# A convolution of three taps: six products for four outputs in place of four for two

## The diff under test

Groups of four outputs are made from six products, so each product has 256 columns for the 1024 tokens of a core and not 512. The banded matrix now gives six combinations for each group of four; the windows hold 8 groups (the first) or 31. A step holds eight K chunks and a block four steps. ScalarE makes multiples of the taps (4, 4 and 2 times), VectorE three sums of 2048 elements. Two products share a bank, a block uses three banks, and the combination of a block's products takes two instructions on ScalarE and eight on VectorE. The two evictions of each bank in the input transform become one. The heads' weights get slots of their own.

```diff
-WP = 57
+QW = 31
+Q0 = 8
+XROWS = 4 * (Q0 + QW * (NW - 2)) + 128
+NPT = 6
+BW = NPT * QW
+PSC = 2.0 / 15.0
...
-CJ = 8
+CJ = 4
+JD = DC // CJ
+JE = JD * 128
 RAW_SLOTS = 4
+HW_SLOTS = 4
 SUM_SLOTS = 3
...
+def quads_of(w):
+    return (0, Q0) if w == 0 else (Q0 + QW * (w - 1), QW)
+def rows_of(w):
+    return 48 if w == 0 else 128
...
+    def conv_bank(cc, m):
+        return B[3 * (cc % 2) + m // 2][:, (m % 2) * 256:(m % 2 + 1) * 256]
+    def conv_pair(cc, m):
+        return B[3 * (cc % 2) + m // 2][:, :]
...
-                    i = pe.matmul(bank[:, q * 4 * WP:q * 4 * WP + 4 * n],
+                    i = pe.matmul(bank[:, q * BW:q * BW + NPT * n],
...
-                for m, src in ((0, w4[:, 0]), (3, w4[:, 1]), (1, u4[:, 0]), (2, u4[:, 1])):
-                    if m == 1:
-                        pe.wait_ge(S["gs"], n + 1)
-                    for d in range(4):
-                        dc = j * 4 + d
-                        i = pe.matmul(bank[m][:, :], src[:, d, :], vt[:, m, dc, :],
-                                      start=(dc == 0), stop=(dc == DC - 1))
+                for m, src in ((0, w3[:, 1]), (1, w3[:, 0]), (2, u4[:, 0]), (3, u4[:, 1]),
+                               (4, u4[:, 2]), (5, u4[:, 3])):
+                    if m == 2:
+                        pe.wait_ge(S["gs"], 2 * n + 1)
+                    elif m == 4:
+                        pe.wait_ge(S["gs"], 2 * n + 2)
+                    for d in range(JD):
+                        dc = j * JD + d
+                        i = pe.matmul(conv_bank(cc, m), src[:, d * 128:(d + 1) * 128], vt[:, m, dc, :],
+                                      start=(dc == 0 and m % 2 == 0), stop=(dc == DC - 1), skip_group_check=True)
...
+    def transform_copy(copy, w, k):
+        q0, n = quads_of(w)
+        return copy(vt[:, :, 2 * k:2 * k + 2, q0:q0 + n].rearrange("p i c t -> p c i t"),
+                    B[k % 8][:, 0:2 * BW].rearrange("p (c x) -> p c x", c=2)[:, :, 0:NPT * n]
+                    .rearrange("p c (i t) -> p c i t", i=NPT))
...
     def v_sums(ve, n):
...
+        odd = w3[:, 2:3, :].broadcast_to([128, 2, JE])
...
+        ve.wait_ge(S["gs_m"], 3 * n + 2)
+        ve.tensor_tensor(u4[:, 2:4, :], u4[:, 2:4, :], w3[:, 0:2, :], op=ALU.add).then_inc(S["gs_u"], 1)
         ve.wait_ge(S["gs_u"], n + 1)
+        ve.wait_ge(S["gs_m"], 3 * n + 3)
+        ve.tensor_tensor(u4[:, 0:2, :], u4[:, 2:4, :], odd, op=ALU.add).then_inc(S["gs"], 1)
+        ve.wait_ge(S["gs"], 2 * n + 1)
+        ve.tensor_tensor(u4[:, 2:4, :], u4[:, 2:4, :], odd, op=ALU.subtract).then_inc(S["gs"], 1)
+
+    def v_conv_halves(ve, cc):
+        ve.wait_ge(S["cv_t"], 2 * cc + 2)
+        ve.scalar_tensor_tensor(ysum[:, :], conv_pair(cc, 4), PSC, ydif[:, :],
+                                op0=ALU.mult, op1=ALU.add).then_inc(S["cv_s"], 1)
+        ve.wait_ge(S["cv_s"], 2 * cc + 1)
+        ve.scalar_tensor_tensor(ydif[:, :], conv_pair(cc, 4), -PSC, ydif[:, :],
+                                op0=ALU.mult, op1=ALU.add).then_inc(S["cv_s"], 1)
 
     def v_conv_out(ve, cc):
...
+        s1, s2, d1, d2 = ysum[:, 0:256], ysum[:, 256:512], ydif[:, 0:256], ydif[:, 256:512]
+        ve.scalar_tensor_tensor(y[:, 2, :], s1, 0.5, s2, op0=ALU.mult, op1=ALU.add).then_inc(S["cv_z"], 1)
...
+        ve.scalar_tensor_tensor(y[:, 3, :], d1, 0.25, yend[:, 256:512], op0=ALU.mult, op1=ALU.add).then_inc(S["cv_z"], 1)
 
     def v_conv(ve):
         for cc in range(CC3):
             for j in range(CJ):
                 v_sums(ve, cc * CJ + j)
-                if j == 2 and cc > 0:
+                if cc > 0 and j == 1:
+                    v_conv_halves(ve, cc - 1)
+                if cc > 0 and j == 2:
                     v_conv_out(ve, cc - 1)
...
+    def s_multiples(sc, n):
+        w3, u4 = raw[n % RAW_SLOTS], gsum[n % SUM_SLOTS]
+        sc.wait_ge(RS[n % RAW_SLOTS], 16 * (n // RAW_SLOTS + 1))
+        if n >= SUM_SLOTS:
+            sc.wait_ge(S["conv"], n - SUM_SLOTS + 1)
+        sc.mul(u4[:, 2, :], w3[:, 1, :], 4.0).then_inc(S["gs_m"], 1)
+        sc.mul(u4[:, 3, :], w3[:, 0, :], 4.0).then_inc(S["gs_m"], 1)
+        sc.mul(w3[:, 2, :], w3[:, 2, :], 2.0).then_inc(S["gs_m"], 1)
+
+    def s_conv_out(sc, cc):
...
+        sc.activation(ydif[:, :], conv_pair(cc, 2), AF.Identity, bias=cbias[:, cc:cc + 1],
+                      scale=PSC).then_inc(S["cv_t"], 1)
+        sc.activation(yend[:, :], conv_pair(cc, 0), AF.Identity, bias=cbias[:, CC3 + cc:CC3 + cc + 1]
+                      ).then_inc(S["cv_t"], 1)
+
     def s_conv(sc):
...
+            for j in range(CJ):
+                s_multiples(sc, cc * CJ + j)
+                if cc > 0 and j == 1:
+                    s_conv_out(sc, cc - 1)
+        s_conv_out(sc, CC3 - 1)
```

More of the change, by code:

```diff
@@ L64 @@
 O_SUM = 192512
-O_T = 198656
+O_RAWS = (180224, 98304, 104448, 110592)
+O_SUMS = (116736, 186368, 194560)
+O_T = 124928
 POOL = 202752
@@ L107, in build_nc @@
     lcon = nc.dram_tensor("lcon", [128, 2400], BF16, kind="ExternalInput").ap()
-    band_in = nc.dram_tensor("band", [128, 4 * WP + 128], BF16, kind="ExternalInput").ap()
+    band_in = nc.dram_tensor("band", [128, BW + 128], BF16, kind="ExternalInput").ap()
     biasb_in = nc.dram_tensor("biasb", [128, 64], F32, kind="ExternalInput").ap()
@@ L121, in build_nc @@
     biasb = sb("biasbuf", [128, 64], F32)
-    band = sb("bandbuf", [128, 4 * WP + 128], BF16)
+    band = sb("bandbuf", [128, BW + 128], BF16)
+    cbias = sb("cbias", [128, 2 * CC3], F32)
     id_b = sb("id_b", [128, 128], BF16)
@@ L138, in carve @@
         return nc.alloc_sbuf_tensor_at(name, shape, dtype, offset=pool_base + off).ap()
-    vt = carve("vt", O_V, [128, 4 * DC * 512], BF16).rearrange("p (i c t) -> p i c t", i=4, c=DC)
+    vt = carve("vt", O_V, [128, NPT * DC * 256], BF16).rearrange("p (i c t) -> p i c t", i=NPT, c=DC)
     xq = carve("xq", O_X, [128, 8 * 1024], BF16).rearrange("p (c t) -> p c t", t=1024)
@@ L147, in build_nc @@
     xb = [carve(f"xb{i}", O_X + 32768 + i * 8192, [128, D], BF16) for i in range(2)]
[L148 to L151, removed]
+    raw = [carve(f"raw{i}", O_RAWS[i], [128, 3 * JE], BF16).rearrange("p (g e) -> p g e", g=3)
+           for i in range(RAW_SLOTS)]
+    gsum = [carve(f"gsum{i}", O_SUMS[i], [128, 4 * JE], BF16).rearrange("p (g e) -> p g e", g=4)
+            for i in range(SUM_SLOTS)]
+    ysum = carve("ysum", O_T, [128, 512], F32)
+    ydif = carve("ydif", O_T + 2048, [128, 512], F32)
+    yend = carve("yend", O_T + 4096, [128, 512], F32)
+    hw = [carve(f"hw{i}", O_RAW + i * 3072, [128, 1024], BF16) for i in range(HW_SLOTS)]
     qh = carve("qh", 0, [128, 8 * 1024], BF16).rearrange("p (c t) -> p c t", t=1024)
@@ L157, in build_nc @@
     pj = carve("pj", 65536, [128, 64 * 512], BF16).rearrange("p (f k c) -> p f k c", f=8, k=8)
-    hw = [carve(f"hw{i}", O_RAW + i * 3072, [128, 1024], BF16) for i in range(RAW_SLOTS)]
     pb3 = [carve(f"pb3{i}", O_RAW + i * 3072 + 2048, [128, 512], BF16) for i in range(4)]
@@ L222, in build_nc @@
     BT = [b.bitcast(BF16) for b in B]
-    names = ("gp a_bn a_ag a_va a_sd a_ri a_nm a_ap a_mm a_ea a_ed gs_u gs_p gs conv cv_t cv_a cv_y cv_z "
+    names = ("gp cb a_bn a_ag a_va a_sd a_ri a_nm a_ap a_mm a_ea a_ed gs_m gs_u gs conv cv_t cv_s cv_u cv_z "
              "cg cge vg vge pbu pbc sc mx ex rc pn pt ptc av avc wog woe "
@@ L232, in build_nc @@
     RS = [es.enter_context(nc.semaphore(f"sem_raw{i}")) for i in range(RAW_SLOTS)]
+    HW = [es.enter_context(nc.semaphore(f"sem_hw{i}")) for i in range(HW_SLOTS)]
     VS = es.enter_context(nc.semaphore("sem_wv"))
@@ L262, in head_of @@
         return 2 * (s % 8) + s // 8
+    def conv_bank(cc, m):
+        return B[3 * (cc % 2) + m // 2][:, (m % 2) * 256:(m % 2 + 1) * 256]
+    def conv_pair(cc, m):
+        return B[3 * (cc % 2) + m // 2][:, :]
+    HB = (B[6], B[7], B[0], B[1])
     def pe_input_transform(pe):
@@ L267, in pe_input_transform @@
         for w in range(NW):
-            p0, n = pairs_of(w)
-            rows = 2 * n + 2
+            q0, n = quads_of(w)
+            rows = 4 * n + 2
             pe.wait_ge(S["a_ap"], w + 1)
@@ L280, in pe_input_transform @@
                     dc = 2 * k + q
-                    i = pe.matmul(bank[:, q * 4 * WP:q * 4 * WP + 4 * n],
+                    i = pe.matmul(bank[:, q * BW:q * BW + NPT * n],
                                   xb[w % 2][0:rows, dc * 128:(dc + 1) * 128],
-                                  band[0:rows, 0:4 * WP].rearrange("p (i t) -> p i t", t=WP)[:, :, 0:n],
+                                  band[0:rows, 0:BW].rearrange("p (i t) -> p i t", t=QW)[:, :, 0:n],
                                   start=True, stop=True)
@@ L310, in pe_heads @@
         for pr in range(2):
-            pe.wait_ge(S["cv_z"], 8 * (pr + 1))
-            pe.wait_ge(S["cv_y"], 8 * (pr + 1))
+            pe.wait_ge(S["cv_z"], 32 * (pr + 1))
             for hc in range(8):
                 c = pr * 8 + hc
-                n = N_CONV + c
```

(132 more changed lines are left out.)

17 lines of the change are left out of this document (3 added, 14 removed).

## What the kernel has to compute

```python
x = x + layernorm(attn(layernorm(x)))
x = x + layernorm(ffn(layernorm(x)))

def attn(inputs):                       # inputs (2, 4096, 4096), conv_w (3, 4096, 3072)
    x = lax.conv_general_dilated(inputs, conv_w, window_strides=(1,), padding='SAME', ...) + conv_b
    q, k, v = jnp.split(x, 3, axis=-1)  # 1024 channels each
    ...                                 # heads, attention in blocks of 128, output projections
```

## The kernel as it stood

| | before |
|---|---|
| time, median of three runs | 4621.06 us |
| span of the profiled execution, slowest core | 4616.3 us |
| spans of the eight cores | 4606.9 to 4616.3 us |
| TensorE matmul busy | 4354.7 us (94%) |
| TensorE weight load busy | 1986.9 us (43%) |
| VectorE busy | 1848.0 us (40%) |
| ScalarE busy | 545.5 us (12%) |
| share of line 305 (the convolution's matmuls) in the chain that ended last | 14% |
| line 281 (the input transform's matmuls) in that chain | 1% |

### Its profile

The page is one execution under the profiler, slowest core; times in us unless marked ns, Lnnn a source line. Parts: engine busy times, 40 slices in busy tenths (PEclk is TensorE's granted clock), DMA queues, the critical chain, the costliest instruction groups (busy, mean ns, idle before and its releaser), DMA issues.

```text
span 4616.3 us, 57129 instructions; the slowest of 8 cores (4606.9 to 4616.3 us)
## 1 busy us (share of the span) xinstructions
PE 4354.7 (94%) x20743; PEld 1986.9 (43%) x21157; DVE 1848.0 (40%) x3523; ACT 545.5 (12%) x1089; POOL 4.2 (0%) x11
## 2 busy tenths in 40 slices
PE   3899999889999999999999999999899999999994
PEld 2444444444444444444444444444344444344442
DVE  5444444559655554554555555555200000101002
ACT  5200000346001010010010010010000000000001
POOL 0000000000000000000000000000000000000000
PEclk7899999999999999999999999999999999999997
DMA  5233333437344444444444444444656555676654
GB/s 184 79 114 114 116 113 114 133 113 240 123 137 140 144 142 134 143 143 137 141 146 134 143 143 134 143 142 137 202 169 169 166 169 163 175 217 181 180 151 171
DMA packets 255181, 685.82 MB, mean 149 GB/s; under 512 B 25398, under 2 KB 33718, under 8 KB 244022
## 3 DMA queue, kind: packets, MB, share of 16 engines
q1 hardware_dynamic: 241484, 641.29, 46.6%
q10 hardware_dynamic: 13424, 40.85, 2.5%
HBM read 625.94 MB, written 56.10 MB: 148 GB/s over the span
## 4 chain that ended last, share of the span: by engine, by line
PE 90%; DMA 4%; DVE 3%; issue 2%; ACT 1%; SPq 0%; DVEq 0%; POOLq 0%; another core or an unknown queue 0%; ACTq 0%
PE bank L517 26%; PE bank L569 24%; PE bank L305 14%; PE bank L491 7%; PE bank L502 6%; PE bank L496 6%; DMA hring<-dn_s 3%; PE bank L458 2%; DVE st L633 1%; PE bank L389 1%; PE bank L325 1%; PE bank L524 1%; PE bank L281 1%; DMA hw<-qk_s 1%; DMA xw<-xs 0%
## 5 line engine op out<-in xcount | busy, mean ns | idle before, releaser
L517 PE MATMUL bank<-xln,usb 128*128 128x512 bf16 x5390 | 1195.8, 379 | 7.3 <-DVE usb L903 1.3
L517 PEld LDWEIGHTS bank<-xln,usb 128*128 128x128 bf16 x5504 | 538.5, 98 | 650.9 <-issue 1.8
L569 PE MATMUL bank<-hid1g,hring 128*128 128x512 bf16 x2692 | 606.5, 380 | 24.0 <-DMA hring<-dn_s 20.9
L569 PE MATMUL bank<-hid0g,hring 128*128 128x512 bf16 x2693 | 603.1, 380 | 15.0 <-DMA hring<-dn_s 12.0
L971 DVE COPY ffn<-bank 128x512 bf16<-128x512 bf16 x64 | 27.2, 424 | 1126.2 <-PE bank L589 1126.2
L569 PEld LDWEIGHTS bank<-hid1g,hring 128*128 128x128 bf16 x2752 | 267.1, 98 | 344.6 <-issue 33.7
L569 PEld LDWEIGHTS bank<-hid0g,hring 128*128 128x128 bf16 x2752 | 267.4, 98 | 332.3 <-issue 18.4
L305 PE MATMUL bank<-vt,raw 128*128 128x512 bf16 x1504 | 361.2, 380 | 4.0 <-DVE gsum L650 2.4
L305 PE MATMUL bank<-vt,gsum 128*128 128x512 bf16 x1506 | 360.4, 379 | 1.6
L901 DVE TENSOR_TENSOR usb<-rawb 128x512 bf16<-128x512 bf16 x344 | 145.5, 423 | 477.6 <-DMA rawb<-gu_s 296.2
L491 PE MATMUL bank<-sx,rawa 128*128 128x512 bf16 x1344 | 322.8, 380 | 3.9 <-DVE sx L801 1.9
(11 more groups left out here) (133 smaller groups left out, 2685.6 us busy)
## 6 DMA issues: line engine op xcount, KB each, us to landing
hring<-dn_s SPq DMA_DIRECT2D x640, 256.0 KB, 2.8
rawb<-gu_s SPq DMA_DIRECT2D x258, 512.0 KB, 3.7
rawa<-gu_s SPq DMA_DIRECT2D x172, 512.0 KB, 5.0
raw<-conv_s SPq DMA_DIRECT2D x192, 384.0 KB, 3.3
rawb<-gu_s SPq DMA_DIRECT2D x86, 544.0 KB, 5.3
hid_d<-hstage ACTq DMA_DIRECT2D x43, 512.0 KB, 2.7
xw<-xs SPq DMA_DIRECT2D x9, 2048.0 KB, 10.4
xh<-xs SPq DMA_DIRECT2D x16, 1024.0 KB, 8.5
```

Of the source, the lines that this page charges most:

```text
L517: m = pe.matmul(bank[:, :], u2(n, quad)[:, k * 128:(k + 1) * 128], rhs[:, 4 * i + k, :], start=(i == 0 and k == 0), stop=False)
L569: i = pe.matmul(B[dc % 2][:, :], w[:, ti * 128:(ti + 1) * 128], hch(t, k), start=(k == 0), stop=False)
```

## Timing with the edit

New time over old: 0.9626, so faster.

The changed kernel takes 4456.03 us (median of five runs) beside 4623.12 us for the kernel before (median of five as well); the ratio is 0.9626, with a 95% interval of 0.9599 to 0.9654. The ratio leaves out the runs in which the cores of a die had a lower granted clock and took longer, which leaves three of the changed kernel's five, 4450.15 to 4456.03 us.

A forecast was written before the change was run, and what follows sets the result against it. The prediction took TensorE to bound the convolution, its matmuls' distance following their columns. From 4621 us it took 163 for the convolution and 14 for the input stage, added 3: 4447 us, predicted as 4450, range 4420 to 4520.

The forecast's parts named there:

- The products: Convolution on TensorE: 4608 matmuls of 256 columns at 0.109 us each, half of 217 ns, make 502 us.
- barely fits: Convolution: the weight load beside each matmul, busy for 98 ns, still fits in the matmul's 108.5 ns, barely.
- The saving of the stage: Convolution: fewer columns save about 163 us, all of it on the path that sets the end.
- VectorE was forecast at 18.2 us in a block of 20.9: Convolution: sums 14.4 us, halves and outputs 3.8 us per block of output channels; fits, with little to spare.
- The sums of 2048 elements: Convolution on VectorE: about 1.2 us each, twelve in a block make 14.4 us.
- the six outputs: Combination of a block's products on VectorE: six outputs of 0.4 us each.
- The strongest way to slower: VectorE sums with repeated operand at 2292 ns: kernel near 4700 us, or 4600 with two of three slow; slower 0.04.
- The input stage: Ten larger ScalarE evictions a window take about 4.1 us, not 5.12; with a shorter first load, 14 us saved.
- The longer last combination: End of the convolution: the longer combination of the last block gives back 2 or 3 us.

## Review

### Why the prediction was right

The forecast was 4450 us, and the kernel takes 4456.03 us. The main cause is the number of columns that TensorE streams in the convolution: 4608 matmuls of 256 columns are three quarters of 3072 of 512, and the stage shrank from 664.7 us to 507.1 us, 157.6 of the 161.0 us by which the traced core became faster. That columns alone set it is shown by two runs with the sums and multiples left out: at 256 columns a matmul left every 108.9 ns, as in the changed kernel (108.8 ns), and the stage took 503.0 us; at 192 columns one left every 83.1 ns and the stage took 384.2 us.

Step by step:

- The products were forecast at 109 ns each, half of the 217 ns of 512 columns, and 502 us. In the trace of the changed kernel 4592 of them stand in the chain of waits as one piece of 502.9 us. The weight load beside a matmul has a record of 98 ns; that it "barely fits" was too careful, since with 192 columns the matmuls follow one another in 83 ns with a load each. By the Trainium skill, "TensorE: Matmul & The Clock Gate", section Back-to-back issue gap, a matmul alone needs its columns at 2.4 GHz and a fixed 2.5 ns, by estimate 109.2 ns for 256 columns; the trace agrees with 108.8 ns. The same section has another figure for matmuls with a weight load each, about 131 ns at 512 columns, and that the trace of the kernel before does not bear out: it shows 215.5 ns.
- The saving of the stage was forecast at 163 us and came out at 157.6 us. (Its own terms, 666.9 us for the products before and 502 for those after, make 165.) The sum left out the start: TensorE's first 16 matmuls need only the taps, but the next wait for ScalarE's multiples and two sums, a chain that starts behind ScalarE's last eviction. Without sums and multiples the stage is 4.1 us shorter. Of this 2.5 us is the wait itself; most of the rest is the granted clock, which was at 0.50 behind the wait and cost some 1.4 us.
- VectorE was forecast at 18.2 us in a block of 20.9 and is busy for 89.5% of it, 18.7 us. The sums of 2048 elements took 1225 to 1231 ns (forecast 1.2 us); the six outputs were forecast at 0.4 us each, and the four that write every fourth element have records of 727 to 784 ns. The forecast left out VectorE's waits for its own results: by it 2.7 us of a block were free, and some 1.1 us were. That the margin is thin was right: with the multiples moved from ScalarE to VectorE, which adds 4.0 us to its block, the blocks took 23.84 us and not 20.96, the chain of waits in mid-stage ran through VectorE alone, and the kernel took 4508.05 us. With each sum and each multiple split in two, the kernel took 4482.08 us and TensorE waited 30.6 us for sums; there the loads of the taps and ScalarE are on the chain as well. The larger steps and ScalarE's part are thus worth about 26 and 52 us (the second from one run), and belong to the change as much as the algorithm does.
- The strongest way to slower, sums at the slow rate of 2292 ns because one operand is repeated, did not come about: the repeated operand is repeated over whole rows of 1024, and such a sum takes 1225 ns, like the one without repetition. The attention's product, from which the slow rate was taken, still takes 2292 ns; it differs in two things, one value repeated over 128 neighbours and an operand in f32 (`rinv`), and no run tells which of them slows it. By the Trainium skill, "VectorE: DVE Perf Modes", section The perf-mode tier table, a sum of two bf16 tensors in SBUF runs at most at two elements a cycle, 1224 ns for 2048, and an operation of one tensor and a constant at four. The trace agrees on both: 1225 ns, and some 420 ns for a multiple of 1024 where a sum of that size takes 684.
- The input stage was forecast 14 us shorter, by ScalarE's evictions in every window, and is 11.3 us shorter. The size is near, but the path was another one. The evictions of a window did fall from 5.12 to 3.84 us, but in the middle windows the chain of waits leaves them after the first one or two and goes on through 16 of TensorE's small matmuls (3.21 us before, 2.65 after), VectorE's evictions and VectorE's statistics, for which ScalarE then idles (5.2 us before, 5.7 after). The windows follow one another in 14.1 us where it was 14.9. Of the 11.3 us the first window's earlier start makes 1.6, the windows between 7.6, and 2.1 the last one, behind which TensorE does wait for all of ScalarE's evictions.
- The longer last combination was forecast to give back 2 or 3 us; the heads take 2.8 us longer. No run tests this by itself, but the chain of waits bears it out. In the trace of the changed kernel it goes from the last output of the combination over a memset on GpSimd that waits for it, and over small transfers that wait for the memset, to a load of the heads' weights that is issued behind them and for which TensorE waits:

```profile
647.93 0.77 DVE xv L701
648.80 1.83 POOLq L1425
653.37 8.17 DMA hw<-qk_s
```

  The combination ends 6.2 us after the heads' first matmul, where it was 3.8 before, and TensorE's first wait for such a load takes 5.3 us where it was 3.2.
- The down products' 6.4 us weren't forecast. Their cause stays open. They lie in code that stayed as it was, and between traces of kernels that are alike behind the convolution everything from the heads to the end differs by up to 9.5 us.

### What to carry to other kernels

Where TensorE is busy without a gap and the distance of its matmuls follows their columns, an algorithm with fewer columns pays nearly in full (157.6 of 163 us here), as long as the work that it puts on other engines stays under the new and shorter block; count that work against the block after the change, not before. Count with it the engine's waits for its own results, which left 1.1 us of a block of 20.96 free where the busy time alone left 2.2. With so little to spare the size of the instructions decides: splitting the sums and multiples in two cost 26 us of a gain of 167 us. Look also at what the first step has to wait for: here it cost 4 us once, a third of it in clock. Weight loads could be left out of the sum for matmuls down to 192 columns: they hid behind all of them here. Fewer columns were not tried.

### What the runs showed of the hardware that was not expected

- Matmuls of 192 columns with a weight load each follow one another in 83.1 ns, less than the 98 ns of a weight load's record.
- VectorE's instructions of 256 elements from f32 to f32 have records of 412 to 454 ns; those that write bf16 to every fourth element have 727 to 784 ns, and they start 0.52 to 0.58 us apart where the next one starts 0.37 us after one that writes f32 in a row. VectorE's timeline of after shows both (start, duration, instruction; the first two write the strided outputs):

```profile
419.44 0.73 DVE L691 SCALAR_TENSOR_TENSOR xk<-ysum 128x256 bf16<-128x256 f32 x1
419.96 0.79 DVE L693 SCALAR_TENSOR_TENSOR xk<-ydif 128x256 bf16<-128x256 f32 x1
420.54 0.46 DVE L695 SCALAR_TENSOR_TENSOR ysum<-ysum 128x256 f32<-128x256 f32 x1
420.91 0.41 DVE L697 SCALAR_TENSOR_TENSOR ydif<-ydif 128x256 f32<-128x256 f32 x1
421.45 0.74 DVE L699 SCALAR_TENSOR_TENSOR xk<-ysum,yend 128x256 bf16<-128x256 f32 x1
```

- A bf16 operand that is repeated over rows of 1024 costs VectorE nothing (1225 against 1231 ns).
- After 2.5 us without work at the start of the convolution the granted clock was 0.50 on six of eight cores, and some 1.4 us went with it; in the run without sums and multiples, which has no such wait, it was 1.00 there on all eight.
